# A two-way state-space layer with two layer norms: the lead stage's put-back a visit earlier, one split half behind the seeds, and the last pair tile by tile

**Profiler page.** One profiled execution on the slowest core, in us unless ns is written; L12 is line 12 of the kernel. 1 busy time (PEld: TensorE's weight loads), 2 busy tenths in 40 slices (PEclk: granted clock), 3 DMA queues, 4 the chain that ended last, 5 costly groups with the idle time before them and its releaser, 6 DMA issues.

```text
span 531.5 us, 7142 instructions
## 1 busy us (share of the span) xinstructions
PE 511.1 (96%) x2322; PEld 416.0 (78%) x2322; DVE 414.4 (78%) x679; ACT 410.0 (77%) x669; POOL 383.5 (72%) x265
## 2 busy tenths in 40 slices
PE   8999997959999999999999999999999999999995
PEld 5588876848888888888888888888888887777784
DVE  8999998286879477986679478897479587887585
ACT  3756593567879888898888888798888978888872
POOL 7999375538866787686876768586895756699973
PEclk9999998979999999999999999999999999999999
DMA  8426987542556846476446847558344657441233
GB/s 283 191 81 180 205 188 228 149 118 62 177 160 197 226 131 178 121 215 162 160 160 160 226 110 217 159 174 221 138 152 111 155 158 237 117 162 41 81 118 120
DMA packets 24437, 85.41 MB, mean 161 GB/s; under 512 B 2896, under 2 KB 3920, under 8 KB 20304
## 3 DMA queue, kind: packets, MB, share of 16 engines
q1 hardware_dynamic: 19792, 68.17, 37.4%
q0 software_dynamic: 4608, 16.78, 17.2%
HBM read 68.16 MB, written 16.78 MB: 160 GB/s over the span
## 4 chain that ended last, share of the span: by engine, by line
PE 69%; POOL 4%; ACT 2%; issue 1%; DVE 1%; POOLq 0%; ACTq 0%
PE pu L431 14%; PE pf L507 8%; PE py L457 8%; PE py L467 8%; PE py L459 8%; PE pf L502 8%; PE pu L437 7%; PE pf L489 4%; POOL st_lo L938 2%; PE pu L507 2%; POOL s_lo L952 1%; PE pu L502 1%; ACT st_hi L640 1%; ACT g L699 1%; POOL g L967 0%
## 5 line engine op out<-in xcount | busy, mean ns | idle before, releaser
L457 PE MATMUL py<-st_hi,ct_hi 128*128 128x512 f32 x256 | 103.8, 406 | 5.8 <-ACT py L674 5.6
L967 POOL TENSOR_TENSOR g<-g 128x1024 f32<-128x1024 f32 x32 | 76.7, 2400 | 35.4 <-ACT g L699 35.4
L459 PE MATMUL py<-st_hi,ct_lo 128*128 128x512 f32 x256 | 101.3, 396 | 0.0
L938 POOL TENSOR_TENSOR st_lo<-st,st_hi 128x1024 fp32r<-128x1024 f32 x32 | 77.0, 2406 | 24.1 <-ACT st_hi L640 24.1
L1110 DVE TENSOR_TENSOR prod<-pu,tab 128x1024 f32<-128x1024 f32 x30 | 36.7, 1224 | 71.6 <-PE pu L437 70.5
L952 POOL TENSOR_TENSOR s_lo<-g,s_hi 128x1024 fp32r<-128x1024 f32 x32 | 77.7, 2429 | 17.3 <-ACT s_hi L720 17.3
L674 ACT ACTIVATE py<-x_b,d_sb 128x512 f32<-128x512 f32 x124 | 80.8, 684 | 5.2 <-ACT g L699 0.4
L699 ACT ACTIVATE g<-py 128x1024 f32<-128x1024 f32 x64 | 65.1, 1017 | 24.4 <-PE py L467 24.4
L467 PE MATMUL py<-st_lo,ct_hi 128*128 128x512 f32 x256 | 69.5, 394 | 0.3 <-POOL st_lo L938 0.3
L926 POOL TENSOR_TENSOR x_lo<-x_a,x_hi 128x1024 fp32r<-128x1024 f32 x24 | 57.7, 2404 | 11.8 <-ACT x_hi L634 11.8
L457 PEld LDWEIGHTS py<-st_hi,ct_hi 128*128 128x128 f32 x256 | 48.8, 190 | 18.4 <-issue 8.0
(11 more groups left out here) (170 smaller groups left out, 1035.0 us busy)
## 6 DMA issues: line engine op xcount, KB each, us to landing
x_b<-x_dram SPq DMA_DIRECT2D x29, 1024.0 KB, 5.7
g<-x_dram POOLq DMA_DIRECT2D x32, 512.0 KB, 7.7
out_dram<-res SPq DMA_DIRECT2D x64, 256.0 KB, 2.0
x_a<-x_dram SPq DMA_DIRECT2D x28, 512.0 KB, 4.5
x_b<-x_dram SPq DMA_DIRECT2D x4, 512.0 KB, 7.5
g<-ct_dram SPq DMA_DIRECT2D x1, 1024.0 KB, 8.4
g<-wt_dram SPq DMA_DIRECT2D x1, 1024.0 KB, 11.2
x_a<-x_dram SPq DMA_DIRECT2D x1, 1024.0 KB, 6.9
```

What stands on the lines that cost most here:

```text
L457: nc.tensor.matmul(py[:, k, :], ct_hi[:, 2 * d + c, P * h:P * h + P], st_hi[:, c, :], start=False, stop=False, skip_group_check=True)
L459: mm = nc.tensor.matmul(py[:, k, :], ct_lo[:, 2 * d + c, P * h:P * h + P], st_hi[:, c, :], start=False, stop=False, skip_group_check=True)
L938: nc.gpsimd.tensor_tensor(st_lo[:, :, :], st[:, :, :], st_hi[:, :, :].bitcast(f32), ALU.subtract).then_inc(st_lo_ready, 1)
L967: nc.gpsimd.tensor_tensor(total, total, g2[:, e, :, :], ALU.add).then_inc(added, 1)
```

**Starting point.**

| What | Value |
|---|---|
| time, median of 3 | 533.67 us |
| the profiled execution's own time | 533.72 us |
| its span in the trace | 531.5 us |
| TensorE matmuls busy | 511.1 us, 96% |
| VectorE busy | 414.4 us, 78% |
| ScalarE busy | 410.0 us, 77% |
| GpSimd busy | 383.5 us, 72% |
| TensorE's mean granted clock | 0.989 |

**Reference program.**

```python
def _s5(x, ...):
    Bu = x.astype(complex64) @ B_bar.T
    _, xs = associative_scan(_bin_op, (La, Bu), axis=1)      # x_t = Lambda_bar * x_{t-1} + Bu_t
    ys = real(xs @ C_tilde.T) + D * x
    return gelu(ys, approximate=False)

att = _s5(x, fwd...) + flip(_s5(flip(x, 1), bwd...), 1)
x = layernorm(x + att)
x = layernorm(x + x @ (w_ternary * scale).T)
```

**Patch.** There are three parts. (1) ScalarE writes the waiting input of visit 9, `LEAD - 1`, in visit 8 instead of visit 9. (2) In visit 7 the second half of a split input (high part on ScalarE, low part on GpSimd) is moved behind the seeds and behind the add. (3) The last pair is normalised one tile at a time; its last tile is written in two halves, the first stored through SyncE, the second through ScalarE.

```diff
+        LATE_HALF = (7,)
@@ sync: store
+                    columns = slice(0, H)
                     if pair == PAIRS[END] and k == 1:
                         sp.wait_ge(last_ready, 1)
+                        columns = slice(0, H // 2)
                     else:
                         sp.wait_ge(final_ready, 2 * pair + k + 1)
-                    sp.dma_start(out_d[NK * b + c, P * t:P * t + P, :], res[:, t, :]).then_inc(stored[t], 16)
+                    sp.dma_start(out_d[NK * b + c, P * t:P * t + P, columns], res[:, t, columns])\
+                      .then_inc(stored[t], 16)
@@ scalar
+            def store_last_half():
...
+                columns = slice(H // 2, H)
+                act.wait_ge(last_ready, 2)
+                nc.scalar.dma_start(out_d[NK * b + c, P * t:P * t + P, columns], res[:, t, columns])\
+                  .then_inc(stored[t], 16)
@@ scalar: for q in range(LEAD)
                 if n is not None:
                     gelu(n, 0)
                     seeds(n, 1)
+                if q == LEAD - 2:
+                    waiting_input(q + 1)
                 if splits(q):
                     x_high(splits(q), 0)
+                if splits(q) and q not in LATE_HALF:
                     x_high(splits(q), 1)
                 if q == LEAD - 1:
-                    waiting_input(q)
                     scaled(PAIRS[LEAD])
                     high(PAIRS[LEAD])
...
                     seeds(Y_OF[q + 1], 0)
+                if q in LATE_HALF:
+                    x_high(splits(q), 1)
@@ scalar: end
             final(PAIRS[END])
+            store_last_half()
@@ gpsimd
+            def tile_factors(pair, k):
+                pool.wait_ge(var_ready, pair + k + 1)
+                if k == 0:
+                    pool.wait_ge(final_ready, 2 * pair)
+                one = slice(k, k + 1)
+                nc.gpsimd.tensor_tensor(rstd[:, one], var[:, one], minus_half[:, one], ALU.pow).then_inc(rstd_ready, 1)
+                pool.wait_ge(rstd_ready, pair + k + 1)
+                nc.gpsimd.tensor_tensor(shift[:, one], neg_mean[:, one], rstd[:, one], ALU.mult)\
+                  .then_inc(shift_ready, 1)
@@ gpsimd: for q in range(LEAD)
-                if splits(q):
+                if splits(q) and q not in LATE_HALF:
                     x_low(splits(q), 1)
...
                 if n is not None:
                     add(n, 1)
+                if q in LATE_HALF:
+                    x_low(splits(q), 1)
@@ gpsimd: for q in range(ALONE, END + 1)
                 if q < END:
                     sum_low(PAIRS[q + 1])
-                norm_factors(PAIRS[q])
+                    norm_factors(PAIRS[q])
+            tile_factors(PAIRS[END], 0)
+            tile_factors(PAIRS[END], 1)
@@ vector
-            def final(pair, k):
...
+            def tile_variance(pair, k):
+                dve.wait_ge(w_stats, 2 * pair + k + 1)
+                V.bn_aggr(mv[:, k, :], stats[:, k, :]).then_inc(w_moments, 1)
...
+            def last_tile(pair, k):
+                t = (2 * pair + k) % TB
+                dve.wait_ge(shift_ready, pair + k + 1)
+                dve.wait_ge(stored[t], 16 * (len(FEEDS) - 1))
+                for columns in (slice(0, H // 2), slice(H // 2, H)):
+                    V.tensor_scalar(res[:, t, columns], feed_bank(pf, pu, pair, k)[:, columns], rstd[:, k:k + 1],
+                                    shift[:, k:k + 1], ALU.mult, ALU.add).then_inc(last_ready, 1)
@@ vector: for q in range(ALONE, END + 1)
                 tile_stats(PAIRS[q], 0)
-                tile_stats(PAIRS[q], 1)
-                variance(PAIRS[q])
-            final(PAIRS[END], 1)
+                if q < END:
+                    tile_stats(PAIRS[q], 1)
+                    variance(PAIRS[q])
+            tile_variance(PAIRS[END], 0)
+            tile_stats(PAIRS[END], 1)
+            tile_variance(PAIRS[END], 1)
+            last_tile(PAIRS[END], 1)
```

More of the change, by code:

```diff
@@ L391, in _ @@
             for t in range(TB):
-                sp.wait_ge(stored[t], 16 * len(FEEDS))
+                sp.wait_ge(stored[t], 16 * (len(FEEDS) + (t == TB - 1)))
         @block.tensor
@@ L750, in final @@
                                          bias=shift[:, k:k + 1], scale=rstd[:, k:k + 1]).then_inc(final_ready, 1)
+            def store_last_half():
+                pair, k = PAIRS[END], 1
+                f, half = divmod(pair, 2)
+                b, c, _ = FEEDS[f]
+                t = 2 * half + k
+                columns = slice(H // 2, H)
+                act.wait_ge(last_ready, 2)
+                nc.scalar.dma_start(out_d[NK * b + c, P * t:P * t + P, columns], res[:, t, columns])\
+                  .then_inc(stored[t], 16)
             first_turn()
@@ L1219, in variance @@
                 op.then_inc(var_ready, 1)
-            def final(pair, k):
[L1222 to L1226, removed]
+            def tile_variance(pair, k):
+                dve.wait_ge(w_stats, 2 * pair + k + 1)
+                V.bn_aggr(mv[:, k, :], stats[:, k, :]).then_inc(w_moments, 1)
+                dve.wait_ge(w_moments, pair + k + 1)
+                dve.wait_ge(r_term, pair - PAIRS[TAIL_AT])
+                if k == 0:
+                    dve.wait_ge(shift_ready, pair)
+                V.tensor_scalar(neg_mean[:, k:k + 1], mv[:, k, 0:1], -1.0, None, ALU.mult)
+                V.tensor_scalar(var[:, k:k + 1], mv[:, k, 1:2], r_var[:, pair % 2, k:k + 1], None, ALU.add)\
+                 .then_inc(var_ready, 1)
+            def last_tile(pair, k):
[5 more added lines that the diff above has]
+                                    shift[:, k:k + 1], ALU.mult, ALU.add).then_inc(last_ready, 1)
             tables_setup()
```

**Forecast.** TensorE, busy 96% of the span, was taken as the bound, so only its waits and slow clock could give time back. 2.85 + 4.5 - 0.2 + 4.1 + 0.4 = 11.6 us, so 522.1 us, range 520.6 to 526.0.

**Outcome.** The edit saved 2.5% of the run time.

The kernel takes 520.50 us after the change (median of 4 runs, 520.42 to 520.62) against 533.62 us before (median of 4, 533.08 to 534.51). The ratio is 0.9753, with a 95% interval of 0.9736 to 0.977: 13.1 us less. The profiled execution itself took 520.43 us, with a span of 518.6 us and a mean granted clock of 0.998. The forecast, 522.1 us, had the direction and the mechanism of the two waits, but its range ended at 520.6 us, 0.1 us above the median.

The account below looks back on a forecast made before the run.

Parts of the forecast that it names:

- the two waits: Around the lead stage's start, TensorE's 2.85 us wait for the seeds and 4.5 us wait for the scan's states are removed.
- the slow clock: After each of the two stalls TensorE runs partly at 1.2 instead of 2.4 GHz; without stalls about 4.1 us return.
- the end: On the last tile, shorter statistics (0.2 us) and earlier, smaller stores (perhaps 0.2 us) save 0.4 us.
- single-tile statistics: At the kernel's close, computing statistics for one tile at a time saves some 0.2 us.
- the early first tile and a half-sized last store: At the kernel's close, finishing the first tile earlier and halving the last store save perhaps 0.2 us more.
- a slightly longer next wait: The next seeds still follow a gelu, so TensorE waits about 1.2 us in place of 1.0: minus 0.2.
- the other engines had room for the moved work: Seeds written by about 84.7 us, before TensorE asks; ScalarE's gap a visit earlier fits the 1.0 us input copy.
- its two halves: Lost TensorE work: 1.1 us behind the wait for seeds, 1.5 and 1.3 us behind the wait for states.
- The rival: ScalarE's moved copy waits for centred weights, GpSimd's low part comes late, new stalls: about 535.5 us; chance of slower 0.02.

**Why the prediction was right in direction and too small.**

**The main cause.** The kernel became 13.1 us faster because TensorE, busy 96% of the time, lost two waits at the start of the lead stage, of 2.85 and 4.49 us, and with them the slow clock that followed each. With the put-back moved alone the kernel took 526.5 instead of 534.1 us, with the split half moved alone 529.75 us, and between the output product at 79 us and the first feed-forward the two together made TensorE 11.7 us quicker. The end gave another 1.3 us.

**The step that failed: the end, 0.4 us in the forecast.** It gave about 1.3 us, which is 0.9 of the 1.5 us by which the whole gain was forecast too small. With the last pair tile by tile alone the kernel took 532.6 us instead of 534.1, 0.9 to 2.5 us less. Three things make it up.

- The single-tile statistics were sized about right: 2.49 us from the last statistics to the last write before, 2.16 after, 0.33 instead of 0.2 us.
- From the last write to the end of the span 3.1 us passed before and 2.3 to 2.45 once the first tile was ahead, where the forecast had 0.2 us for the early first tile and a half-sized last store together. Before, both tiles' stores were ready together: the last one was issued 0.3 us behind its write, since SyncE issued the other first, and then both moved at the same time. A tile ahead takes away both. The half-sized store has no share in it: with one whole write and one whole store the end took 5.4 us, with two halves 5.5, as the smaller store saves what the slower pair of half writes costs.
- The forecast had no term for the time outside the recorded span. It was 2.13 to 2.28 us in every run of the experiments without this part of the change and 1.83 to 1.93 us in every run with it. That it belongs to this part is thereby shown; why is open.

**The two waits, 2.85 + 4.5 us less 0.2 for a slightly longer next wait.** Right in mechanism, 0.3 us too small. Both waits are gone from the trace, and the one behind them went from 1.00 to 1.25 us. What TensorE gained is a little more than the brackets say: the first wait held it up by 3.0 us and the second by 4.64. A bracket counts from the recorded end of the matmul ahead, and matmuls of 512 columns are recorded as 0.39 us long while they start every 0.23 us, so each bracket leaves out 0.16 us. The forecast that the other engines had room for the moved work held as well. ScalarE wrote the seeds by 84.5 us (forecast 84.7), and the put-back found the centred weights ready but for 0.35 us.

**The slow clock, 4.1 us in the forecast.** Right, with 4.3 us measured, but its two halves were off in opposite ways. From the product behind the first wait to the second output product TensorE took 7.19 us before (88.62 to 95.81 us) and 5.44 after: 1.75 us, where the forecast had 1.1. It read one window of 4 us, and the clock was still low in the next:

```profile
92.00:96.00 4.00, 4.00 (x16) 3.24 (x15) 0.90 (x2) 2.33 (x3) 2.06 (x2) 0.85 0.80 141
```

Behind the second wait the forecast had 2.8 us, and 2.55 were measured (7.42 - 5.12 us from the transposes to the feed-forward, and the 0.25 of the longer wait). That the clock loss belongs to the waits is shown, not argued: with the put-back moved alone the clock is 1.00 behind the transposes and 0.57 behind the wait that was kept, and with the split half moved alone it is 1.00 at 88 us and 0.75 and 0.50 behind the other. "TensorE: Matmul & The Clock Gate" of the Trainium skill (What's actually happening) names the same two levels, 1.2 GHz idle and 2.4 GHz busy, and says that it is no boost but a gate that activity opens. The trace agrees with the levels: matmuls of 512 columns start every 0.43 us in the slow stretch at 118 us and every 0.23 us elsewhere.

**What is left.** 0.2 us came from the first input landing earlier in the profiled execution, which the change does not touch. With the end (0.9), the waits (0.3) and the clock (0.2) that is the gap between 11.6 and 13.1 us, to within rounding. All of these went the same way, and the range left 1.5 us below the forecast and 3.9 above it. That the median missed its lower bound by only 0.1 us says little for either.

**The rival.** The forecast's way to a slower kernel, about 535.5 us, was that the put-back would hold up ScalarE while it waited for the weights, that the other half's low part would come late on GpSimd, and that new stalls would bring the slow clock back. The put-back held ScalarE up by 0.35 us, in a gap. The low part was written by 88.5 us, and TensorE took no product with it before 95.4 us.

**What to carry to other kernels.**

When the busiest engine is near its limit, look for its few waits and ask which instruction of a feeding engine stands needlessly ahead in that engine's program order; here two reorderings of work that was done anyway gave nearly all of the gain. Price such a wait with the slow clock that follows it on TensorE, and read that in windows that go on until the clock is back at 1.00: here it added 4.3 us to the 7.7 us that the two waits held TensorE up. At the end of a kernel make the last tiles ready one after the other rather than together, so that the last store is issued at once and has the DMA engines to itself; cutting the last store in two did not help. Compare the kernel's time as well as the span of the trace, since 0.3 us of this gain lay outside the span.

**What was not expected of the hardware.**

The kernel's spread went with the first of the two waits, the shorter one. With both waits the kernel before ran between 533.2 and 535.5 us in 13 runs, with mean granted clocks of 0.984 to 0.989. With the wait of 2.8 us alone the times were 525.70 to 527.32 us in four runs (0.993 to 0.998), but with the 4.49 us wait alone only 529.60 to 529.86 us (0.989 to 0.990), and with neither 520.42 to 520.62 us (0.998 in each).

The traces show what varied. Products that start every 0.43 instead of 0.23 us set in about 1.2 us after the first wait in the kernel before (at 89.9 us), about 0.6 us after it with the end changed alone (there the wait was 2.57 us), and at once with the put-back moved alone. The mean clock of the stretch from 88 to 92 us was 0.73, 0.59 and 0.57, yet the time lost up to the second output product was 1.75, 1.73 and 1.48 us: the lowest mean went with the smallest loss, because in that trace the slow products were over within the window. So a window's mean is a poor price unless it holds the whole slow stretch. The wait left by the change, 1.25 us, had no slow clock behind it at all. How long a wait may be before the clock falls was not tried.
